# Row differences of the convolution's input on VectorE instead of GpSimd

**Profiler page.** One profiled execution on the slowest core, in us unless ns is written; L12 is line 12 of the kernel. 1 busy time (PEld: TensorE's weight loads), 2 busy tenths in 40 slices (PEclk: granted clock), 3 DMA queues, 4 the chain that ended last, 5 costly groups with the idle time before them and its releaser, 6 DMA issues.

```text
span 1940.4 us, 25587 instructions
## 1 busy us (share of the span) xinstructions
PE 1659.6 (86%) x8424; PEld 878.8 (45%) x8424; DVE 1404.4 (72%) x2078; ACT 1316.0 (68%) x1836; POOL 1403.4 (72%) x1096
## 2 busy tenths in 40 slices
PE   1666767678887689999999899999999988999999
PEld 0344434434444445455555455455555533334443
DVE  6788888888888988788889888788888643334111
ACT  1488888887776788777778798776778862224442
POOL 0578887876776899877778899877788973326553
PEclk8889888989998899999999999999999999999999
DMA  3122222257773234767753345667632258864332
GB/s 99 33 88 77 88 77 88 77 197 250 272 248 105 93 104 147 246 246 242 266 173 110 115 132 202 223 239 260 240 127 93 93 193 306 297 229 129 122 122 81
DMA packets 226067, 316.73 MB, mean 163 GB/s; under 512 B 18065, under 2 KB 159889, under 8 KB 225937
## 3 DMA queue, kind: packets, MB, share of 16 engines
q1 hardware_dynamic: 225936, 315.11, 48.0%
HBM read 179.77 MB, written 134.74 MB: 162 GB/s over the span
## 4 chain that ended last, share of the span: by engine, by line
PE 57%; DVE 16%; POOL 12%; ACT 8%; issue 6%; DMA 0%; SPq 0%; ACTq 0%; DVEq 0%
PE psum L856 26%; PE psum L810 12%; PE psum L821 9%; PE psum L835 8%; POOL sq L331 2%; POOL sq L324 2%; POOL pol L327 2%; POOL raw L302 2%; POOL split L297 2%; DVE Z L622 1%; ACT L416 1%; DVE pol L638 1%; ACT Z L391 1%; ACT L411 1%; DVE fold L618 1%
## 5 line engine op out<-in xcount | busy, mean ns | idle before, releaser
L856 PE MATMUL psum<-conv_in,convw 128*128 128x512 f16 x2880 | 649.2, 382 | 30.5 <-DVE outs L661 28.9
L821 PE MATMUL psum<-Grow,split 128*128 128x512 f16 x1536 | 405.0, 420 | 100.8 <-DVE Z L622 100.7
L856 PEld LDWEIGHTS psum<-conv_in,convw 128*128 128x128 f16 x2880 | 277.7, 97 | 394.5 <-issue 38.8
L835 PE MATMUL psum<-Gcol,Z 128*128 128x258 f16 (+1 forms) x3072 | 387.2, 273 | 22.7 <-DVE trf L630 22.5
L835 PEld LDWEIGHTS psum<-Gcol,Z 128*128 128x128 f16 x3072 | 298.9, 98 | 112.4 <-issue 64.4
L821 PEld LDWEIGHTS psum<-Grow,split 128*128 128x128 f16 x1536 | 160.7, 108 | 309.1 <-issue 178.1
L810 PE MATMUL psum<-arena,mixw 128*128 128x512 f32 x512 | 251.6, 615 | 40.9 <-issue 40.9
L435 ACT ACTIVATE outs<-psum,gn 128x512 f32<-128x512 f32 x128 | 99.7, 779 | 258.1 <-PE psum L856 220.4
L405 ACT ACTIVATE sq<-trf 128x512 f32<-128x512 f32 x256 | 147.1, 622 | 176.6 <-DVE trf L630 172.6
L315 POOL TENSOR_TENSOR conv_in<-x1t,conv_in 128x1560 f16<-128x1560 f32 x64 | 204.4, 3193 | 83.5 <-ACT conv_in L429 83.5
L622 DVE TENSOR_TENSOR Z<-psum,Z 128x1024 f16<-128x1024 f32 x128 | 155.3, 1213 | 129.5 <-ACT Z L391 129.5
(11 more groups left out here) (148 smaller groups left out, 2279.5 us busy)
## 6 DMA issues: line engine op xcount, KB each, us to landing
pol_dram<-pol SPq DMA_DIRECT2D x128, 512.0 KB, 3.1
arena<-pol_dram SPq DMA_DIRECT2D x128, 512.0 KB, 5.4
x1t<-x_dram SPq DMA_DIRECT2D x64, 640.0 KB, 4.7
raw<-x SPq DMA_DIRECT2D x64, 512.0 KB, 4.6
arena<-x SPq DMA_DIRECT2D x128, 256.0 KB, 5.2
x_dram<-arena SPq DMA_DIRECT2D x256, 128.0 KB, 2.7
out<-outs SPq DMA_DIRECT2D x256, 128.0 KB, 2.2
Zmid<-Z SPq DMA_DIRECT2D x256, 2.0 KB
```

What stands on the lines that cost most here:

```text
L821: ins = T.matmul(psum[:, f, :], split[:, k, xt, f, c, kb, :], Grow[:, gt, kb].rearrange("p i r -> p (i r)"), start=(kb, xt, gt) == terms[0 ...
L835: ins = T.matmul(dst, Z[:, m % 2, f, zt, ri, P * j:P * j + P], Gcol[:, gt, c0:c0 + 2 * w], start=(ri, zt, gt) == terms[0], stop=f == 1 and ...
L856: ins = T.matmul(psum[:, 5 + n, :], convw[:, b % 2, wt, (0, 2, 1)[n], kx, :], conv_in[:, k % 2, xt, blocks, 4 - kx:4 - kx + W], start=(kx, ...
```

**Timings so far.**

| | us |
|---|---|
| median of 3 runs (1942.72 to 1944.79) | 1944.78 |
| profiled execution | 1942.22 |
| its span in the profile | 1940.4 |
| busy TensorE / VectorE / ScalarE / GpSimd | 1659.6 / 1404.4 / 1316.0 / 1403.4 |

**Computes.**

```
x: (4, 32, 256, 256) fp32; _gn: normalisation over groups of 2 channels
x = x + conv1x1_w( concat(|Y|, angle(Y)/pi) )    Y = 2-D fractional Fourier transform of _gn(x)
x = x + conv5x5(reflect_pad(_gn(x)), weight)     32 -> 32 channels
```

**Change tried.**

`chunk_differences`, three subtractions for each chunk, moves from GpSimd's program to VectorE's, with the same operands and semaphores. In VectorE's loop it stands right behind `pad_x1` of the same chunk, at the head of a step and ahead of everything else that the step does. GpSimd's loop keeps `chunk_lo`.

```diff
@@ gpsimd
-            def chunk_differences(k):
-                buf = x1t[:, k % 2]
-                pool.wait_ge(S["xc_pad"], k + 1)
-                G.tensor_tensor(buf[:, 5, :], buf[:, 2, :], buf[:, 3, :], ALU.subtract).then_inc(S["xc_extra"], 1)
-                G.tensor_tensor(buf[:, 0, :], buf[:, 0, :], buf[:, 1, :], ALU.subtract)
-                pool.wait_ge(S["xc_extra"], k + 1)
-                G.tensor_tensor(buf[:, 2:5:2, :], buf[:, 2:5:2, :], buf[:, 1:4:2, :], ALU.subtract).then_inc(S["xc_dif"], 1)
-
...
-                if chunk_at(n, 2) is not None:
-                    chunk_differences(chunk_at(n, 2))
@@ vector
+            def chunk_differences(k):
+                buf = x1t[:, k % 2]
+                dve.wait_ge(S["xc_pad"], k + 1)
+                V.tensor_tensor(buf[:, 5, :], buf[:, 2, :], buf[:, 3, :], ALU.subtract).then_inc(S["xc_extra"], 1)
+                V.tensor_tensor(buf[:, 0, :], buf[:, 0, :], buf[:, 1, :], ALU.subtract)
+                dve.wait_ge(S["xc_extra"], k + 1)
+                V.tensor_tensor(buf[:, 2:5:2, :], buf[:, 2:5:2, :], buf[:, 1:4:2, :], ALU.subtract).then_inc(S["xc_dif"], 1)
...
                 if chunk_at(n, 2) is not None:
                     pad_x1(chunk_at(n, 2))
+                    chunk_differences(chunk_at(n, 2))
```

**Estimate beforehand.** Without the mix GpSimd was taken as nearly full, with it TensorE as setting the pace, in the convolution-only end neither. 1944.8 - 12 + 4 = 1936.8 us, predicted as 1937, range 1921 to 1957 us.

**After the run.** New time over old: 1.0055, so slower.

| | before | after |
|---|---|---|
| median, us | 1942.72 | 1953.32 |
| profiled execution, us | 1942.22 | 1952.02 |
| span in its profile, us | 1940.4 | 1950.2 |
| busy TensorE / VectorE / ScalarE / GpSimd, us | 1659.6 / 1404.4 / 1316.0 / 1403.4 | 1663.9 / 1498.1 / 1316.0 / 1238.4 |

The ratio after to before is 1.0055 with a 95% interval of 1.0036 to 1.0074: slower by about 10.6 us. One of the five executions after the change took 5971.55 us, for which no cause is known; it is left out of the ratio, and the other four took 1952.02 to 1954.70 us. The time before, 1944.78 us when the prediction was made, is 1942.72 us with two more executions. GpSimd lost 165 us of work and VectorE gained 94.

What follows compares the result with a forecast made beforehand.

Steps and rivals of the forecast that it cites:

- Gain in the steps without the mix: Convolution chunks beside channels without the 1x1 mix, GpSimd nearly full: TensorE idles about 24 us, of which perhaps 12 us gained.
- Charge in the steps with the mix: Some 25 chunks each put 2 us on VectorE ahead of the row products' split; most fits in slack, 4 us charged.
- the forecast wait: In the mix stretches, TensorE waits for VectorE's split of the row products (L622, 1.21 us), behind the differences.
- VectorE's time for a chunk: The three differences, 1,040 elements, should take VectorE about 2.0 us, estimated from a 508-element fp32 operation of 0.983 us.
- The way to the other side, stalls beside GpSimd: VectorE's SBUF operations stall behind GpSimd's: 3 to 4 us per chunk, about 1965 us in all; slower given 0.32.
- The reciprocal behind the differences: Differences now precede VectorE's reciprocal, for which GpSimd's quotient waits; much of the 24 us cap lost, perhaps 12 us left.
- VectorE is faster at the same subtraction: The three differences per chunk: 2.76 us taken off GpSimd, against about 2.0 us estimated on VectorE.

**Why the prediction was wrong: a gain was expected where the charge on VectorE made a loss.**

The main cause of the loss: the three differences put work on VectorE, for whose results TensorE already waited, and that charge was larger than what relieving GpSimd gave back. It cost about 22.7 us; relieving GpSimd gave back 11.5 us. With the differences left out on both engines the kernel took 1930.66 us, against 1942.13 before and 1953.32 after the change.

The forecast went by two kinds of steps of the pipeline, both with chunks of the convolution beside channel images: in one the 1x1 mix of earlier images does not run and GpSimd is nearly full, in the other the mix runs too. The profiles, cut at the same points of the program, give for all the steps of a kind (us):

| kernel | without the mix | TensorE busy in it | with the mix |
|---|---|---|---|
| before | 408.1 | 370.3 | 438.9 |
| without differences on either engine | 404.6 | 364.7 | 431.4 |
| one-input work of the same undisturbed length in their place on VectorE | 409.6 | 367.2 | 441.8 |
| the change | 421.3 | 377.5 | 441.7 |

Each line is one profile. Up to the first chunk the kernels hardly differ, and yet it is normalised at 638.4 us in the profile of the change and at 644.9 us in that of the kernel without differences; so a few us in a line may be variation, and the medians above are what the totals rest on.

**Gain in the steps without the mix, forecast at 12 us: this step failed.** They grew by 13.2 us. The forecast took the time in which TensorE idles there, some 24 us, for the most that a relief of GpSimd could win, and kept half of it. The relief was 3.5 us there (408.1 - 404.6). That it was 11.5 us over the whole kernel, near the forecast 12, is chance: that figure already had a loss taken off, and was for these steps alone. In the longest of these stretches GpSimd fell from 180.39 to 154.45 us busy, and the stretch shortened only from 195.2 to 190.5 us; TensorE's wait for VectorE's part of the convolution's output stayed (10.8 us before, 11.3 us without differences). That an engine is 92% busy over a stretch did not mean that a relief of 26 us there would be worth much.

Against that relief stood a charge of 16.7 us (421.3 - 404.6), where the forecast took off some 12 us. VectorE was busy for 163.24 of 195.2 us in the longest of these stretches, which looks like 32 us to spare. The waits say otherwise: 13.9 us of it ended with ScalarE's first fp16 part of the row products, and after the change that wait was still 14.3 us. The 6.5 us of waiting for GpSimd's product ahead of the reciprocal did take up work, 0.4 us for each of 16 steps, while the differences brought 2.39 us for a chunk, 1.2 us a step.

**Charge in the steps with the mix, forecast at 4 us because "most fits in slack": the size was near by luck.** They grew by 2.8 us of 438.9. That is a charge of 10.3 us (441.7 - 431.4) less a relief of 7.5 us (438.9 - 431.4), on which the forecast did not count. Nor does the forecast wait show: in the first of these stretches TensorE does not wait for the split of the row products on VectorE. Its main wait is one of 3.4 us, at the products of the mix (2.4 us before), for which the profile names no cause.

**VectorE's time for a chunk, estimated at 2.0 us: near.** It was 2.39 us in the longest stretch without the mix and 1.55 us in the median, most of the chunks beside a quiet GpSimd. The estimate came from a mean of 0.983 us that held waits itself: after the change the same group has a mean of 0.674 us.

**The way to the other side, stalls beside GpSimd: the mechanism was right, its size too large.** It was put at 3 to 4 us for a chunk and 1965 us in all; the chunk took 2.39 us and the kernel 1953.32. With work of the same length that has a single SBUF input in place of the differences, the kernel took 1943.14 us, about 10 us less than with the subtractions; no such instruction took over 532 ns, while the subtraction with a median of 430 ns took up to 1376. The Trainium skill, page SBUF — State Buffer, section "SBUF: two separate sides", says that VectorE operations with two SBUF inputs and GpSimd operations that read SBUF contend for a pair of ports, and that "whichever ... starts first gets the pair for the whole instruction; the other fully blocks". The trace agrees: 430 ns with GpSimd idle, up to 1376 ns beside it, and for a one-element addition 159 ns with GpSimd idle and 3071 ns beside a GpSimd subtraction of 3.14 us.

**Where those 10 us lie: in the steps without the mix, and most of it in TensorE's own time.** The steps with the mix, in which the granted clock was 1.00 of the full 2.4 GHz, are as long with the subtractions as with the one-input work (441.7 and 441.8 us). Those without it are 11.7 us longer with the subtractions, and TensorE is busy for 10.3 us more of them (377.45 against 367.15). The granted clock in their three stretches was 0.95, 0.92 and 0.94 with the subtractions and 0.97 in each with the one-input work; these are means over times at 2.4 and at 1.2 GHz. Over the whole span it was 0.942 to 0.946 in four executions of the changed kernel and 0.948 to 0.951 in ten with the one-input work. Against the kernel before, about half of the 13.2 us is such time (370.3 us before, 377.45 after). What lowers the clock stays open. An example from the changed kernel's timeline (start, us, engine, work, idle before):

```profile
1079.11 1.96 PE L855 MATMUL psum<-conv_in,convw 128*128 128x512 f16 x7 [2.35 <-DVE outs L659]
1081.04 0.56 PE L788 MATMUL psum<-mv,ones 128*128 128x4 f32 x2
1081.46 3.89 PE L820 MATMUL psum<-Grow,split 128*128 128x512 f16 x12
```

and the same place in the kernel before:

```profile
1078.38 1.69 PE L856 MATMUL psum<-conv_in,convw 128*128 128x512 f16 x7 [2.88 <-DVE outs L661]
...
1080.53 2.75 PE L821 MATMUL psum<-Grow,split 128*128 128x512 f16 x12
```

After the change TensorE had waited 2.35 us for VectorE, and the 12 row products behind that took 3.89 us. Before it, the wait was longer, 2.88 us, and the products took 2.75 us. So the one wait does not explain the lower clock, and how much of the loss would be left at full clock was not tried.

**The reciprocal behind the differences: seen, its cost not shown.** GpSimd's wait for the reciprocal ahead of the quotient grew from 54.3 to 131.5 us over the span. But with one-input work at the same place, ahead of the reciprocal, the kernel took 1943.14 us, so the place alone does not make the loss; and with the differences moved behind the split of the row products it took 1990.33 us, with 34.5 us of waiting for them on ScalarE.

**That VectorE is faster at the same subtraction is true and did not help.** It took 1.55 us in the median where GpSimd took 2.76 us, 1.8 times. The Trainium skill, page GPSIMD Engine Reference, in its introduction, puts VectorE at roughly twice GpSimd's speed in ordinary elementwise work; the trace comes near that.

**What to carry to other kernels.**

Before moving work to an engine that looks 84% busy, split its idle time by what ended it. Here the waits for the engine to be relieved (6.5 us of 32) went when work was added, and the largest wait, for a third engine, was as long after the change (14.3 us) as before (13.9 us); it is not fixed, though, as it fell to 8.4 us when subtractions of nearly the same length were added without relieving GpSimd. Price both sides by a run each: leave the work out for the relief, and put work of the same length in its place for the charge. Then compare these runs with each other for each kind of step: against the kernel before, a charge and a relief in the same step hide each other (2.8 us here for 10.3 less 7.5). In this kernel work with two SBUF operands on VectorE, beside a busy GpSimd, cost more than its undisturbed time (2.39 us against 1.55 us), and the charge was larger with GpSimd loaded (34 us) than with it relieved (22.7 us).

**What the hardware showed that was not expected.**

A reduction with one fp32 SBUF input, `bn_stats`, was not held up by GpSimd at all (510 to 532 ns in 192 instructions, 73 of them beside a GpSimd instruction). The same undisturbed VectorE time cost 12.5 us in that form and 22.7 us as subtractions, which also stretched GpSimd's own work from 1222.0 to 1238.4 us. And placing three short subtractions a few operations later in an in-order engine's step made the kernel 37 us slower than the change itself; another in-order engine, ScalarE, waited 34.5 us for them.
